# Cross-attention on eight cores: products of a zeroed tile and extra turns of the unit matrix on TensorE ahead of the first weight fold

### Which function is being tuned?

```python
def _L0_xattn_ref(q_feat, kv_feat, Wq, bq, Wk, bk, Wv, bv, Wd, bd, g_q, be_q, g_kv, be_kv):
    qn = _layer_norm(q_feat, g_q, be_q)        # (16, 224, 512)
    kvn = _layer_norm(kv_feat, g_kv, be_kv)    # (16, 750, 384)
    q = jnp.einsum('bnq,eq->bne', qn, Wq) + bq
    k = jnp.einsum('bmk,ek->bme', kvn, Wk) + bk
    v = jnp.einsum('bmk,ek->bme', kvn, Wv) + bv
    scores = jnp.einsum('bne,bme->bnm', q, k)
    attn = jax.nn.softmax(scores, axis=-1)
    ctx = jnp.einsum('bnm,bme->bne', attn, v)
    hidden = jnp.einsum('bne,fe->bnf', ctx, Wd) + bd
    return q_feat + hidden
```

### What does the change do?

VectorE zeroes a new tile `spare` first of all, and TensorE multiplies it by itself twice before it waits for the unit matrix. The turns of the unit matrix become 9. One more turn follows `turn_vecs`, two follow `spread_k_rows`, and two more follow a wait for the first `k_sum`. All these products write to banks 4 and 5 of PSUM, which `turn_x` fills later. The loads and everything behind the first fold stay as they were.

```diff
-WARM_UP = 8
+WARM_UP = 9
+        spare = sb("spare", [P, P])
+        spare_ready = sem("spare_ready")
+            def keep_busy(n):
+
+                for i in range(n):
+                    nc.tensor.transpose(ps[:, 4 + i % 2, 0:P], ident[:], ident[:])
+
...
+            pe.wait_ge(spare_ready, 1)
+            for i in range(2):
+                nc.tensor.matmul(ps[:, 4 + i, 0:P], spare[:], spare[:], start=True, stop=True)
             pe.wait_ge(ident_ready, 2)
-            for i in range(WARM_UP):
-                nc.tensor.transpose(ps[:, 4 + i % 2, 0:P], ident[:], ident[:])
+            keep_busy(WARM_UP)
             turn_vecs()
+            keep_busy(1)
             spread_k_rows()
+            keep_busy(2)
+            pe.wait_ge(k_sum_ready, 1)
+            keep_busy(2)
             for e in range(EC - 1):
                 for qc in range(QC):
                     fold_a(e, qc)
...
+            nc.vector.memset(spare[:], 0.0).then_inc(spare_ready, 1)
             dve.wait_ge(vecs_turned, 1)
             nc.vector.tensor_copy(vecs[:], ps[:, VEC_BANK, 0:NV]).then_inc(vecs_ready, 1)
```

### What does the profiler show before the change?

How to read it: one execution, slowest core, us unless ns; L and a number is a source line. 1 busy time by engine, 2 the same in 40 slices (tenths; PEclk the granted TensorE clock), 3 DMA queues, 4 the chain that set the end, 5 groups by cost and what they waited for, 6 DMA issues and landing times.

```text
span 81.1 us, 1343 instructions; the slowest of 8 cores (78.7 to 81.1 us)
## 1 busy us (share of the span) xinstructions
PE 74.4 (92%) x455; PEld 64.7 (80%) x455; DVE 55.6 (69%) x158; ACT 42.6 (53%) x73; POOL 44.7 (55%) x57
## 2 busy tenths in 40 slices
PE   2774999999999999999999999999999999999950
PEld 2562455655969999999999988888999999899940
DVE  0017787930588998897747589863788969999540
ACT  3303308612799603899990499999299216160000
POOL 4013758789078999849999999859930000000000
PEclk9999999998888888999988888889999999999999
DMA  0799999998998002999989200000000000000634
GB/s 2 192 271 289 271 261 348 328 367 319 312 351 337 27 0 28 334 269 297 342 294 359 93 4 0 0 0 0 0 0 0 8 0 0 0 0 5 226 103 130
DMA packets 4191, 12.51 MB, mean 154 GB/s; under 512 B 477, under 2 KB 1527, under 8 KB 3799
## 3 DMA queue, kind: packets, MB, share of 16 engines
q1 hardware_dynamic: 4144, 12.40, 48.5%
q10 hardware_dynamic: 39, 0.01, 0.1%
HBM read 11.49 MB, written 0.92 MB: 153 GB/s over the span
## 4 chain that ended last, share of the span: by engine, by line
PE 83%; DMA 6%; DVE 4%; issue 1%; ACT 1%; DVEq 0%
PE ps L315 18%; PE ps L414 12%; PE ps L293 9%; PE ps L292 9%; PE ps L291 9%; DMA wkq<-in_wkq 6%; PE ps L449 4%; PE ps L450 4%; PE ps L451 4%; PE ps L338 3%; PE ps L339 3%; PE ps L341 3%; PE ps L325 2%; DVE cw L818 1%; DVE c_lo L824 1%
## 5 line engine op out<-in xcount | busy, mean ns | idle before, releaser
L315 PE MATMUL ps<-wkc,wkq 128*128 128x385 f32 x32 | 14.6, 624 | 1.2 <-ACT wkc L525 1.2
L315 PEld LDWEIGHTS ps<-wkc,wkq 128*128 128x128 f32 x32 | 7.7, 247 | 7.2 <-issue 5.7
L982 POOL TENSOR_TENSOR rt_lo<-raw_t,rt_hi 128x750 fp32r<-128x750 f32 x6 | 10.9, 1828 | 3.6 <-ACT rt_hi L543 3.6
L987 POOL TENSOR_TENSOR z_lo<-z,z_hi 125x384 fp32r<-125x384 f32 x12 | 11.7, 1010 | 1.2 <-ACT z_hi L558 1.2
L291 PE MATMUL ps<-g_hi,rt_hi 128*125 128x224 f32 x36 | 10.4, 289 | 0.0
L293 PE MATMUL ps<-g_hi,rt_lo 128*125 128x224 f32 x36 | 10.3, 286 | 0.0
L292 PE MATMUL ps<-g_lo,rt_hi 128*125 128x224 f32 x36 | 10.3, 285 | 0.0
L449 PE MATMUL ps<-pt_hi,z_hi 125*128 125x224 f32 x36 | 10.2, 284 | 0.0
L450 PE MATMUL ps<-pt_lo,z_hi 125*128 125x224 f32 x36 | 9.9, 275 | 0.0
L451 PE MATMUL ps<-pt_hi,z_lo 125*128 125x224 f32 x36 | 9.8, 273 | 0.0
L993 POOL TENSOR_TENSOR wvd_lo<-wvd,wvd_hi 128x512 fp32r<-128x512 f32 (+1 forms) x8 | 8.9, 1144 | 1.3 <-ACT wvd_hi L562 1.3
(11 more groups left out here) (112 smaller groups left out, 189.0 us busy)
## 6 DMA issues: line engine op xcount, KB each, us to landing
z<-in_ctx SPq DMA_DIRECT2D x2, 1152.0 KB, 17.2
raw_t<-in_ctx_cols SPq DMA_DIRECT2D x6, 375.0 KB, 13.8
wkq<-in_wkq SPq DMA_DIRECT2D x4, 448.0 KB, 7.9
wvd<-in_wvd SPq DMA_DIRECT2D x4, 448.0 KB, 7.6
wd_rows<-in_wd_rows SPq DMA_DIRECT2D x1, 1024.0 KB, 12.9
x<-in_x SPq DMA_DIRECT2D x2, 448.0 KB, 9.2
x_cols<-in_x_cols SPq DMA_DIRECT2D x1, 896.0 KB, 13.2
out<-x_cols SPq DMA_DIRECT2D x8, 112.0 KB, 1.8
```

The costliest lines, as they stand in the source:

```text
L315: last = nc.tensor.matmul(into, wkq[:, e, at:at + P], wkc[:, e, 0:KD + 1], start=start, stop=stop)
L982: nc.gpsimd.tensor_tensor(rt_lo[b][:, k, :], raw_t[b][:, k, :], rt_hi[b][:, k, :].bitcast(F32), ALU.subtract).then_inc(rt_split, 1)
L987: nc.gpsimd.tensor_tensor(z_lo[b][0:MK, j, :], z[b][0:MK, j, :], z_hi[b][0:MK, j, :].bitcast(F32), ALU.subtract).then_inc(z_split[b], 1)
```

### How long did it take before?

| | |
|---|---|
| measured runs | 81.71 us and 386.17 us (median of the two 233.94) |
| the profiled execution's own time | 82.94 us |
| span of its slowest core (core 5) | 81.1 us |
| spans of cores 0 to 7 | 78.7, 79.9, 79.3, 79.6, 78.8, 81.1, 79.2, 80.2 us |
| mean granted TensorE clock, die 0 and die 1 | 0.934 and 0.927 |
| PE busy over the span | 74.4 us, 92% |
| DVE, ACT, POOL busy | 55.6, 42.6, 44.7 us |
| idle of PE ahead of the first product of L468, L297, L304, L315 (core 5) | 1.5, 0.7, 0.3, 1.2 us |
| share of PE in the chain that ended last | 83% (DMA wkq 6%, DVE 4%) |

### What was expected?

The prediction took TensorE's half pace in the fold to be the bound. The slowest core would come to about 79.5 us against 81.1, 1.6 us off the undisturbed 81.71: 80.2 us, with 78.9 to 82.0 holding it 8 times in 10.

### Did it help?

The edit saved 1.9% of the run time.

The kernel after took 80.97 us (median) against 82.72 us for the kernel before beside it: ratio 0.981, 95% interval 0.975 to 0.987. The forecast was 80.2 us with 78.9 to 82.0. The profiled execution took 81.01 us against 82.94.

What follows compares the result with a forecast made beforehand.

Steps and rivals of the forecast that it cites:

- The main cause: Fold on core 5: TensorE at half pace, 0.64 us steps; about nine records save 0.32 us each, 2.9 us.
- full pace at 7 to 10 us: Start of the fold: with idleness mostly filled and work begun before the unit matrix, TensorE reaches 2.4 GHz then.
- The floor by operands: Turn of the queries, core 5: operands allow about 17.1 us instead of 20.34, 3.2 us earlier; queries normalised at 16.90.
- the 2 to 3 that were forecast: Core 5: microseconds of gain kept to the end, as the chain behind the turn of the queries is TensorE's.
- The sum: Whole kernel: slowest core about 79.5 us against 81.1, so 1.6 us off the undisturbed 81.71 us, about 80.2.
- The other cores: Cores at 78.7 to 80.2 us: they reached full pace sooner and gain less, perhaps half a microsecond.
- The rival: Third and fourth chunk: waits of about 2 us each bring back half pace, 83.5 us; slower by over 2%: 0.09.
- The delay of the first fold: Ahead of the fold: one more turn before the vectors may cost 0.2 us, absorbed by later waits for loads.

Runs made afterwards that it cites:

- the early start alone: Kernel after with the zeroed tile's two products and 9 turns, without the turns behind the small vectors: 87.50 us against 87.34 for the kernel before, ratio 1.002.
- the added turns alone: Kernel after without the zeroed tile and its two products; the 9 turns and those behind the small vectors stay: 86.82 us, ratio 0.990 to the kernel before.

### Why was the prediction right, and which steps missed?

**The main cause.** TensorE did the first folds at 1.2 GHz before and does them at 2.4 GHz now. In the profile of the kernel before, the steps of the fold's weight loads were 0.64 us until 9.8 to 13.4 us, depending on the core, and 0.32 behind; with the change they are about 0.31 us from the first fold on, on all eight cores. So the slowest core (5) starts to turn the queries at 18.24 us instead of 20.17, and ends its span 1.9 us sooner. That TensorE's pace, and not the loads, had set that start is read from the same core before: its queries were normalised at 16.91 us, and TensorE folded without a pause until it turned them at 20.17. The kernel before with the 448 KB load of the second batch's queries left out agrees: it gained nothing (ratio 1.002, 0.999 to 1.005), although VectorE's normalisation also took 2.5 us there instead of 1.0, which delayed two of the cores. That the products bring the gain is shown by the new kernel with its waits but without its added products (1.005, 1.000 to 1.010), beside 0.981 (0.975 to 0.987) for the change itself and 0.988 (0.986 to 0.990) on another chip; the three ratios are of three chips, each against the kernel before on the same chip. The Trainium skill (TensorE: Matmul & The Clock Gate, Part 1) states these two levels, the lower as the default and the upper after sustained work; the steps agree.

**What the change does is make full pace at the first fold the rule.** The prediction held that filling the idleness and starting early brings full pace at 7 to 10 us. Full pace came earlier still, between about 4 and 7 us: the six products that spread the small vectors over the partitions took 0.87 us on two cores, where they took 1.54 before. Not foreseen was how much is chance. The count is over four executions of eight cores each, with and without the change. In kernels that leave weight loads idle for 1.4 to 2.3 us ahead of the fold, 3 of 32 cores were nevertheless at full pace at the first fold, and with the change 29 of 32. With the early start alone it was 3 of 8, and with the added turns alone 5 of 8 within two products. The metric is the slowest of eight cores, so before, the unluckiest one counted: it began to turn the queries at 20.17 us where the mean was 18.51. After, the latest began at 18.87 and the mean was 17.78.

**The floor by operands was set too early.** The prediction let the turn of the queries start at 17.1 us on the slowest core, from the end of their normalisation at 16.90. It started at 18.24. Two things are between: two products of the fourth chunk (four records) stand between its centring and the turn, which took 1.67 us (16.57 to 18.24) and would have given 17.6 us even with the loads of before; and the second batch's queries landed 0.67 us later in this execution (statistics from 13.69 us instead of 13.02). The core therefore kept 1.9 us, just under the 2 to 3 that were forecast. The chain of waits after shows the new limit: load of the second batch's queries until 13.66 us, statistics, scaling, centring until 16.48, last folds.

**The sum started from too low a time, and two sizes offset each other.** The 80.2 us were counted from 81.71 us, which was the lowest of ten executions of the kernel before; their median was 82.72. So the forecast gain was 1.5 us from a base 1.0 us too low, and the measured one is 1.75 us from the median. Of the spans, the slowest was forecast at 79.5 us and measured 79.2: core 5 kept less than the 2 to 3 us given to it, and the others, the longest of which would have set the end at 79.7 with half a microsecond, gained more. That the gain came so near to the forecast is in part luck.

**The other cores gained more than half a microsecond.** Their spans fell by 0.2 to 2.2 us, 1.4 in the mean. On die 1 it is all in the start of the turn; the rest behind it took 61.0 us before and 60.9 after. On die 0 the rest shortened from 61.2 to 59.9 us, and the mean granted clock rose from 0.934 to 0.951. Before, that die was throttled to 0.81 in three stretches, after in two. Over the executions of the new kernel the mean clock of a pair of cores lay anywhere from 0.90 to 0.96, so this is not put down to the change. It cannot explain the ratio alone either: on a chip that stayed at 0.81 to the end, the time from the turn to the end was 66.1 to 66.3 us on every core of all four kernels profiled, so there the gain can only lie ahead of the turn. The measured gain of 0.91 us is about what the turn of the queries came earlier there, 18.64 to 17.83 us in the mean and 19.59 to 18.64 for the latest core. This takes the kernel before without the load of the second batch's queries for the kernel before, whose own starts were not recorded on that chip. Why the chip of the main result gave 1.9% and that one 1.2% is not settled.

**The rival did not come, and it was real.** The strongest way to the other side was a fall back to half pace while TensorE waits about 2 us each for the third and fourth chunk. With the change the weight loads paused for up to 1.94 us and no core fell back behind its first fold. With 448 KB more on the queue ahead of the second batch's queries the pauses were 2.1 to 3.2 us, and three of eight cores fell back, to a granted clock of 0.50: turning the queries took 2.9 to 3.2 us instead of 2.0. The pause alone does not tell which: a core fell back after 2.34 us and another did not after 2.50. That kernel took 89.47 us, against 89.06 for the kernel before with the same load and 87.34 without: with later loads no gain of the change was left. The Trainium skill (TensorE: Matmul & The Clock Gate, Part 1) names idleness as what takes the clock back; this agrees.

**The delay of the first fold was taken too small.** It was put at 0.2 us. The zeroed tile's products ran from 1.04 to 2.06 us, at half pace, and pushed the turns of the unit matrix from 1.52 to 2.06; the vectors were turned at 4.03 us at the earliest instead of 3.42, and the mean first fold moved from 6.84 to 7.15 us, 0.3 us. On core 5 it did not move (7.53 and 7.49). The later waits for the loads took it in, as the prediction had it.

**A cost that was not forecast.** The throttle can come while the fold is still running, and it came sooner in some kernels with full pace at the first fold: on the chip where the change was measured again the granted clock fell to 0.81 at 11.6 to 12.7 us with the change and at 14.1 to 17.7 us in the kernel before without the load of the second batch's queries. That the one brings the other is not shown. On the chip of the main result it fell at 12.6 to 18.1 us with the change and at 14.7 to 17.5 before, on cores 2 and 3 later with the change. With the added turns alone a core at full pace from its first fold kept 1.00 until 15.6 us, and in the new kernel without its added products a core that reached full pace only at 11.7 us had 0.81 from 12.6 us on, together with its neighbour. Core 0 in windows (PE, PEld, DVE, ACT, POOL busy, granted clock, DMA share, GB/s), first with the change measured again, then the kernel before without that load:

```profile
10.00:12.00 2.00, 2.00 (x8) 1.01 (x6) 1.79 (x6) 0.00 (x0) 0.54 (x3) 0.99 1.01 236
12.00:14.00 2.00, 1.35 (x4) 0.68 (x4) 1.40 (x7) 1.39 (x3) 1.68 (x5) 0.81 1.04 337
```
```profile
12.00:14.00 2.00, 2.00 (x8) 1.18 (x7) 1.97 (x8) 1.33 (x2) 1.77 (x4) 1.00 1.02 293
14.00:16.00 2.00, 2.00 (x6) 1.11 (x5) 1.11 (x5) 1.41 (x3) 1.78 (x4) 0.82 0.97 332
```

The fold's step is then 0.40 instead of 0.32 us. In the third chunk the wait for the fourth hides it; in the four records ahead of the turn it costs about 4 x 0.08 = 0.3 us, an estimate from these steps. The Trainium skill (TensorE: Matmul & The Clock Gate, Part 1) describes a current limiter that takes a die to 13/16 of 2.4 GHz some 5 to 20 us after a third core of it has begun dense products; 0.81 agrees. It also says that the limiter holds while the load lasts: on the two chips of the experiments it did, on the chip of the main result it let go several times at 92% busy. And here it took neighbouring pairs of cores, whose clocks fell within 0.3 us of each other, and not always the die. The new kernel without its added products, mean granted clock of the four cores of one die:

```profile
core 0: 85.1 us, clock 0.848
core 1: 85.0 us, clock 0.848
core 2: 77.1 us, clock 1.000
core 3: 76.4 us, clock 1.000
```

### What carries over to other kernels?

Where the weight loads of one instruction form step at twice the distance at the start of a kernel, fill TensorE's idleness right ahead of the first heavy stage with products that nobody reads, and look at all cores, since a lucky one can show full pace without it. Then work out the floor from the operands and add the work that still has to follow the last of them; the gain is bounded by that, here 1.9 of the 3.2 us hoped for on the slowest core. If the operands come so late that the weight loads pause for 2 us and more, the clock can fall back (three of eight cores did here) and the gain is gone.

### What did the hardware show that was not expected?

The granted clock in the records reads 1.00 while TensorE still works at half pace at the start of a kernel (steps of 0.64 us until 13.43 us on core 5 before), but 0.50 after a fall back. At the start only the steps tell the pace.

The fall back needs no long pause. In the new kernel without the load of the second batch's queries, core 2 spread the small vectors with six products in 0.87 us, full pace, paused 0.46, 0.21 and 0.45 us, and had 0.50 granted at its first folds:

```profile
6.00:8.00 2.00, 1.34 (x5) 0.65 (x4) 1.21 (x6) 0.61 (x1) 0.66 (x1) 0.83 1.03 259
8.00:10.00 2.00, 2.00 (x5) 1.08 (x4) 1.24 (x6) 0.79 (x2) 1.24 (x2) 0.50 1.01 280
```

Filler turns step half as far at full pace (0.11 instead of 0.21 us), so a number of them that fills a gap at half pace leaves part of it open at full pace.

VectorE's normalisation of two 112x512 tiles took 1.00 us on most cores, and 2.46 to 2.59 us on core 4 before, core 1 after, and all cores of the two kernels without the load of the second batch's queries. In each of these cases one of the two tiles ended about 0.3 us behind GpSimd's subtraction of 1.8 us: the first tile where both engines' records start within 0.06 us of each other, the second where the subtraction starts 0.3 to 0.5 us after the normalisation. The Trainium skill (SBUF — State Buffer, SBUF: two separate sides) says that an instruction of GpSimd and one of VectorE that uses the pair of ports they share hold it by an exclusive lock for a whole instruction, so that the other waits; a tile that waits out the subtraction agrees. An operand that comes earlier can so meet a neighbour that it missed before.
